# Second attention: eight of twelve probability chunks as high and low float32r parts

### What does this kernel compute?

```python
scale = c ** (-0.5)
k = x @ Wk
v = x @ Wv
q = jnp.einsum('btc,qcd->bqtd', x, Wq)
wei = jnp.einsum('bqtd,bsd->bqts', q, k) * scale
causal = jnp.tril(jnp.ones((t, t), dtype=bool))
wei = jnp.where(causal, wei, -jnp.inf)
wei = jax.nn.softmax(wei, axis=-1)
out = jnp.einsum('bqts,bsd->btqd', wei, v)
out = out.reshape(b, t, -1)
return out @ Wp + bp
```

### What was edited?

For chunks 0, 1 and 4 to 9 (`SPLIT`) ScalarE takes the exponential twice, into float32 `prob` and float32r `prob_hi`; GpSimd subtracts the two into `prob_lo`. `v1r` holds the values' high part, their low part and ones, and `weigh` takes two float32r passes, one for each part of the probabilities. The other four chunks keep the float32 product. `weigh` now follows `scores_T` three chunks behind, across heads, with rings of four buffers. `copy_out` makes one copy of 96 rows into `stage`, and three transfers from SyncE take its parts to `att`, `att_lo` and `sums`; `normalise` adds `att_lo` first. SyncE issues the other transfers of rows as well, in place of GpSimd, and GpSimd's addition for the residual and its gathers are spread between the subtractions. The diff, cut to its core:

```diff
+    RING, LAG = 4, 3
...
-        prob = [sb(f"prob{n}", [P, BANK]) for n in range(3)]
+        v1r = sb("v1r", [P, NT, P], F32R)
+        prob = [sb(f"prob{n}", [P, BANK]) for n in range(RING)]
+        prob_hi, prob_lo = ([sb(f"{part}{n}", [P, BANK], F32R) for n in range(RING)] for part in ("prob_hi", "prob_lo"))
+        stage = [sb(f"stage{n}", [3 * HD, SEQ]) for n in range(2)]
         nmax = sb("nmax", [P, NT])
...
-        att = sb("att", [P, KD, SEQ])
+        att, att_lo = (sb(n, [P, KD, SEQ]) for n in ("att", "att_lo"))
...
+        WHOLE = (2, 3, 10, 11)
+        SPLIT = [c for c in range(NCH) if c not in WHOLE]
+        NS = len(SPLIT)
+
+        TILES_AT = {1: (0, 1), 2: (2,), 3: (3,), 4: (4, 5), 5: (6,), 6: (7,)}
+        GATHER_AT = {0: (0, 1), 1: (2,), 2: (3,), 3: (4, 5), 4: (6,), 5: (7,)}
         NORMALISE_AT = 6
...
+        def wait_scores_read(eng, b, h, c):
+
+            if c in WHOLE:
+                eng.wait_ge(ex, PRIMED + NCH * (HEADS * b + h) + c + 1)
+            else:
+                eng.wait_ge(hi_done, PRIMED + NS * (HEADS * b + h) + SPLIT.index(c) + 1)
...
+            def stack(b, h, earlier=True):
+                if h >= QB:
+                    wait_alone(sp, st_ps, PRIMED + NCH * (HEADS * b + h - QB + 1))
+                elif earlier:
+                    wait_alone(sp, st_ps, PRIMED + NCH * (HEADS * (b - 1) + QB * (HEADS_IN[h] - 1) + h + 1))
+                rows = slice(h % PER * HD, (h % PER + 1) * HD)
+                for r, part in enumerate((q4_hi, q4_hi, q4_lo)):
+                    sp.dma_start(q_rows[h % QB][r * HD:(r + 1) * HD, :].bitcast(F32),
+                                 part[rows, h // PER, :].bitcast(F32)).then_inc(q_in[h % QB], 16)
+            def max_in(b, h):
+                n = HEADS * b + h
+                for r, (row, ready) in enumerate(((nmT_hi, nm_hi), (nmT_lo, nm_lo))):
+                    wait_alone(sp, ready, PRIMED + n + 1)
+                    sp.dma_start(q_rows[h % QB][3 * HD + r:3 * HD + r + 1, :].rearrange("o (t q) -> o t q", q=P).bitcast(F32),
+                                 row[:].bitcast(F32)).then_inc(nm_in[h % QB], 16)
+            def unstage(b, h, half):
+                wait_alone(sp, o_used, PRIMED + HALVES * (HEADS * b + h) + half + 1)
+                rows = slice(h % PER * HD, (h % PER + 1) * HD)
+                cols = slice(half * BANK, (half + 1) * BANK)
+                for r, dst in enumerate((att, att_lo, sums)):
+                    sp.dma_start(dst[rows, h // PER, cols], stage[h % 2][r * HD:(r + 1) * HD, cols]).then_inc(att_in[half][h % 2], 16)
             def sequence(b, earlier, more):
+                if not earlier:
+                    sp.wait_ge(q_lo, PRIMED + 1)
+                    stack(b, 0, False)
+                    stack(b, 1, False)
                 if more:
                     sp.wait_ge(x2_done, PRIMED + b + 1)
                     sp.dma_start(x1[:], tokens(x1_in, b + 1)).then_inc(x1_ld, 16)
+                max_in(b, 0)
                 for h in range(HEADS):
                     n = HEADS * b + h
                     if earlier or h >= 2:
                         sp.wait_ge(compared, PRIMED + n - 1)
                     sp.dma_start(checked[:, h % 2], ffn_weights[:, bass.ds(n * CHECK, CHECK)]).then_inc(check_in[h % 2], 16)
+                    if h + 2 < HEADS:
+                        if h + 2 == PER:
+                            wait_alone(sp, q_lo, PRIMED + KD * b + 2)
+                        stack(b, h + 2, earlier)
+                    if h:
+                        unstage(b, h - 1, 1)
                     if earlier and h == 3:
                         store(b - 1)
+                    if h + 1 < HEADS:
+                        max_in(b, h + 1)
+                    elif more:
+                        wait_alone(sp, q_lo, PRIMED + KD * (b + 1) + 1)
+                        stack(b + 1, 0)
+                    unstage(b, h, 0)
+                if more:
+                    stack(b + 1, 1)
+                unstage(b, HEADS - 1, 1)
...
+            def residue(b, t):
+                if t == 0:
+                    pool.wait_ge(z_done, PRIMED + NT * b)
+                    pool.wait_ge(x2_done, PRIMED + b + 1)
+                ins = nc.gpsimd.tensor_tensor(res[:, t], x2[:, t], bp[:], ALU.add)
+                if t == NT - 1:
+                    ins.then_inc(res_done, 1)
+            def low(b, h, c):
+                n = HEADS * b + h
+                half, t = chunks[c]
+                off = max(0, t - PER * half) * P
+                pool.wait_ge(hi_done, PRIMED + NS * n + SPLIT.index(c) + 1)
+                nc.gpsimd.tensor_tensor(prob_lo[c % RING][:, off:], prob[c % RING][:, off:], prob_hi[c % RING][:, off:],
+                                        ALU.subtract).then_inc(lo_done, 1)
             def sequence(b, earlier, more):
                 for h in range(HEADS):
+                    gathers = [(t, c) for t in GATHER_AT.get(h, ()) for c in range(2)] if more else []
+                    if gathers and h == 0:
+                        wait_alone(pool, rows_ready, PRIMED + b + 2)
+                    for c in SPLIT:
+                        low(b, h, c)
                         if h == 0:
+                            residue(b, SPLIT.index(c))
+                        if gathers and SPLIT.index(c) % 2:
+                            gather(*gathers.pop(0))
+                    assert not gathers
...
+                elif c < 2:
+                    wait_scores_read(pe, b, h - 1, c - 2 + NCH)
                 else:
-                    pe.wait_ge(ex, PRIMED + NCH * n + c - 1)
+                    wait_scores_read(pe, b, h, c - 2)
...
-                pe.wait_ge(ex, PRIMED + NCH * n + c + 1)
                 off = max(0, t - PER * half) * P
-                nc.tensor.matmul(O[half][:, off:], v1[:, t, :], prob[c % 3][:, off:], start=(t == 0), stop=True,
-                                 skip_group_check=(t > 0)).then_inc(pv_ps, 1)
+                if c in WHOLE:
+                    pe.wait_ge(ex, PRIMED + NCH * n + c + 1)
+                    last = nc.tensor.matmul(O[half][:, off:], v1[:, t, :], prob[c % RING][:, off:], start=(t == 0), stop=True,
+                                            skip_group_check=(t > 0))
+                else:
+                    pe.wait_ge(hi_done, PRIMED + NS * n + SPLIT.index(c) + 1)
+                    nc.tensor.matmul(O[half][:, off:], v1r[:, t, :], prob_hi[c % RING][:, off:], start=(t == 0), stop=True,
+                                     skip_group_check=(t > 0))
+                    pe.wait_ge(lo_done, PRIMED + NS * n + SPLIT.index(c) + 1)
+                    last = nc.tensor.matmul(O[half][:, off:], v1r[:, t, :], prob_lo[c % RING][:, off:], start=False, stop=True,
+                                            skip_group_check=True)
+                last.then_inc(pv_ps, 1)
...
                 for h in range(HEADS):
-                    scores_T(b, h, 0)
                     for c in range(NCH):
-                        if c + 1 < NCH:
-                            scores_T(b, h, c + 1)
+                        scores_T(b, h, c)
...
-                        weigh(b, h, c)
+                        if h or c >= LAG:
+                            weigh(b, *divmod(NCH * h + c - LAG, NCH))
+                for c in range(NCH - LAG, NCH):
+                    weigh(b, HEADS - 1, c)
...
-                rows = slice(h % PER * HD, (h % PER + 1) * HD)
                 cols = slice(half * BANK, (half + 1) * BANK)
                 if h == 0 and half == 0:
                     act.wait_ge(pr_ps, PRIMED + NT * b)
-                nc.scalar.activation(att[rows, h // PER, cols], O[half][:HD, :], ACT.Copy)
-                nc.scalar.activation(sums[rows, h // PER, cols], O[half][HD:2 * HD, :], ACT.Copy).then_inc(o_used, 1)
+                act.wait_ge(att_in[half][h % 2], PRIMED + 48 * (HEADS // 2 * b + h // 2))
+                nc.scalar.activation(stage[h % 2][:, cols], O[half][:3 * HD, :], ACT.Copy).then_inc(o_used, 1)
...
-                        if h or c >= 3:
-                            act.wait_ge(pv_ps, PRIMED + NCH * n + c - 2)
-                        nc.scalar.activation(prob[c % 3][:, off:], ST[c % 2][:, off:], ACT.Exp).then_inc(ex, 1)
-                        if c == 1 and h:
+                        if h or c >= RING:
+                            act.wait_ge(pv_ps, PRIMED + NCH * n + c - RING + 1)
+                        nc.scalar.activation(prob[c % RING][:, off:], ST[c % 2][:, off:], ACT.Exp).then_inc(ex, 1)
+                        if c in SPLIT:
+                            nc.scalar.activation(prob_hi[c % RING][:, off:], ST[c % 2][:, off:], ACT.Exp).then_inc(hi_done, 1)
+                        if c == LAG and h:
                             copy_out(b, h - 1, 1)
-                        if c == PER + 2:
+                        if c == PER + LAG:
                             copy_out(b, h, 0)
...
```

(57 more changed lines are left out.)

### What did one profiled run look like?

One profiled execution on the slowest core, in us unless ns is written; L12 is line 12 of the kernel. 1 busy time (PEld: TensorE's weight loads), 2 busy tenths in 40 slices (PEclk: granted clock), 3 DMA queues, 4 the chain that ended last, 5 costly groups with the idle time before them and its releaser, 6 DMA issues. The chain is left out here.

```text
span 2260.9 us, 32665 instructions
## 1 busy us (share of the span) xinstructions
PE 1931.5 (85%) x10598; PEld 1543.1 (68%) x10599; DVE 1276.3 (56%) x2884; ACT 711.2 (31%) x1302; POOL 427.3 (19%) x404
## 2 busy tenths in 40 slices
PE   5988718888888992997997998984999999999996
PEld 4877618888888992555555555543778788788785
DVE  2566526666666566577676677563355355355353
ACT  2332202222222321453552553544222122122121
POOL 0033342222222003412312302101011011011010
PEclk9989859999999996999998999996999999999998
DMA  4112232222222113212321311205200000000000
GB/s 149 57 68 81 69 114 94 74 75 74 74 77 77 40 43 120 76 44 62 88 60 37 95 32 41 73 7 173 74 19 10 10 19 10 9 19 10 10 10 11
DMA packets 75538, 129.13 MB, mean 57 GB/s; under 512 B 9265, under 2 KB 58673, under 8 KB 73777
## 3 DMA queue, kind: packets, MB, share of 16 engines
q1 hardware_dynamic: 51040, 70.76, 9.7%
q0 software_dynamic: 14336, 47.50, 7.1%
q10 hardware_dynamic: 10064, 9.70, 1.2%
HBM read 80.49 MB, written 34.60 MB: 51 GB/s over the span
## 5 line engine op out<-in xcount | busy, mean ns | idle before, releaser
L1591 PE MATMUL mO<-mprob,mv 128*128 128x512 f32 (+3 forms) x768 | 333.3, 523 | 4.5 <-ACT mprob L1718 4.3
L1718 ACT ACTIVATE mprob<-mST 128x512 f32<-128x512 f32 (+3 forms) x384 | 183.3, 490 | 302.7 <-PE mST L1576 214.2
L1248 ACT ACTIVATE eh<-epsH,ebias 128x256 f32<-128x256 f32 x288 | 136.8, 475 | 407.0 <-PE epsH L1212 352.7
L192 PE MATMUL fmm<-fha,fh 128*128 128x512 f32 x1024 | 244.6, 398 | 12.1 <-ACT fh L287 6.6
L1853 DVE TENSOR_REDUCE mnmax<-mS 128x1 f32<-128x128 f32 (+7 forms) x256 | 188.0, 756 | 108.2 <-PE mS L1554 107.7
L192 PE MATMUL fmm<-fhb,fh 128*128 128x512 f32 x1024 | 242.0, 396 | 1.7 <-ACT fh L287 1.7
L1573 PE MATMUL mST<-mq_rows,mk_rows 128*128 128x512 f32 (+3 forms) x384 | 239.9, 635 | 3.0 <-DMA mq_rows<-mnmT_lo 3.0
L192 PEld LDWEIGHTS fmm<-fha,fh 128*128 128x128 f32 x1024 | 192.2, 189 | 64.5 <-ACT fh L287 7.1
L192 PEld LDWEIGHTS fmm<-fhb,fh 128*128 128x128 f32 x1024 | 191.5, 188 | 48.3 <-ACT fh L287 2.2
L327 ACT ACTIVATE fg<-fmm,fscl 128x512 f32<-128x512 f32 x128 | 88.0, 688 | 385.2 <-PE fmm L192 385.2
L277 POOL TENSOR_TENSOR fha<-fg,fha 128x512 fp32r<-128x512 f32 x64 | 82.5, 1290 | 603.9 <-ACT fha L297 603.9
(11 more groups left out here) (277 smaller groups left out, 4092.9 us busy)
## 6 DMA issues: line engine op xcount, KB each, us to landing
first_expert<-expert_weights_dram POOLq DMA_DIRECT2D x8, 2048.0 KB, 8.0
mchecked<-ffn_weights_dram SPq DMA_DIRECT2D x32, 352.0 KB, 3.0
fstaged<-ffn_weights_dram SPq DMA_DIRECT2D x20, 512.0 KB, 3.9
ex<-slots_dram SPq DMA_DIRECT2D x37, 256.0 KB, 2.6
results_dram<-ey ACTq DMA_DIRECT2D x37, 256.0 KB, 2.1
mq_rows<-mq_hi POOLq DMA_DIRECT2D x64, 128.0 KB, 2.6
axs<-xT_dram SPq DMA_DIRECT2D x4, 1024.0 KB, 7.1
axin<-x_dram SPq DMA_DIRECT2D x4, 1024.0 KB, 6.2
```

The costliest lines, as they stand in the source:

```text
L192: last = nc.tensor.matmul(ps, w, rhs[q][:, k, :], start=(k == 0 and q == 0), stop=(k == K - 1 and q == parts - 1))
L1248: nc.scalar.activation(h[:, m % 4], psH[m % 4][:], ACT.Relu, bias=bias[:, b, m:m + 1]).then_inc(h_act, 1)
L1591: nc.tensor.matmul(O[half][:, off:], v1[:, t, :], prob[c % 3][:, off:], start=(t == 0), stop=True, skip_group_check=(t > 0)).then_inc(pv_p ...
L1718: nc.scalar.activation(prob[c % 3][:, off:], ST[c % 2][:, off:], ACT.Exp).then_inc(ex, 1)
```

### How long did it take before?

| | before |
|---|---|
| median of 3 runs | 2261.87 us (2261.5 to 2265.83) |
| profiled execution, its own time | 2262.59 us |
| span of the profile | 2260.9 us |
| PE busy | 1931.5 us (85%) |
| PEld busy | 1543.1 us (68%) |
| DVE busy | 1276.3 us (56%) |
| ACT busy | 711.2 us (31%) |
| POOL busy | 427.3 us (19%) |
| granted TensorE clock, mean | 0.924 |

### Faster or slower?

New time over old: 1.0548, so slower.

| | before | after |
|---|---|---|
| median | 2262.76 us (2261.5 to 2265.83) | 2387.72 us (2383.79 to 2389.66) |
| ratio, 95% interval | | 1.0548 [1.0529, 1.0567] |
| profiled execution, its own time; span | 2262.59; 2260.9 us | 2389.46; 2387.8 us |
| POOL busy | 427.3 us | 662.9 us |
| DVE busy | 1276.3 us | 1402.0 us |

The kernel became 5.5% slower. VectorE writes a head's negated maxima once a head (the rounding into `nmT_hi`), which marks the heads in every trace. Seven such steps make a sequence: before 104.4, 118.8, 118.5 and 110.6 us, after 137.1, 141.4, 141.5 and 107.7 us. So the heads lose 75 us, all in the first three sequences; the three steps from one sequence to the next lose 11.0, 13.3 and 11.2 us; what lies ahead and behind, 16 us. The windows view of before, with the columns of the earlier trace rows: the second sequence's seven steps, then the last five of the last sequence.

The account below looks back on a forecast made before the run. TensorE was taken to set the pace before, ScalarE after, at about 13 us a head. 2262 - 38 (heads) + 10 (what comes back) = 2234 us, range 2200 to 2275 us.

Parts of the forecast that it names:

- A full chunk's product: TensorE, split chunks: two float32r passes take 0.62 us instead of 1.02, 3.0 us less a head, TensorE alone about 11.2 us.
- ScalarE takes over the pace: Heads: second exponentials less two copies add 3.4 us to ScalarE; a head goes from 14.2 to about 13 us.
- The base of 14.2 us a head: Starting length of a head before the change, from the first sequence's eight heads in 114 us.
- GpSimd's subtractions, near 10 us a head: GpSimd: 8 tiles a head at up to 1.29 us; a sequence's head 0 can be GpSimd's, some 3 us each.
- The way to the other side: Heads: subtractions slow row maxima and gathers, every head waits at about 15 us, 2298 us; slower by over 0.2%: chance 0.25.
- About 3 us at a sequence's end: Sequence's end: rows pass through staging transfers, an addition and the value split, costing about 3 us.
- the 38 us forecast: Gain over all heads: 1.2 us a head x 32.
- all that comes back: Losses from GpSimd's head 0 and the sequence's end: 4 x 3 = 12 us or rather less, entered as 10.

### Why was the prediction wrong?

The forecast was 2234 us, faster; measured were 2387.72 us, 5.5% slower. **The cause is GpSimd's subtraction of the low parts**: with it cut to 8 of a chunk's 384 or 512 columns, every wait, product and transfer kept, the kernel took 2260.91 us, 127 us less.

- *A full chunk's product falls from 1.02 to 0.62 us, 3.0 us less a head, so that TensorE alone would need about 11.2 us.* The two passes took 0.40 and 0.39 us and start 0.23 us apart, as forecast. What they save was mis-sized: over the last five heads, which nothing disturbs, TensorE's busy time fell from 73.29 / 5 = 14.7 to 65.85 / 5 = 13.2 us a head. The 1.02 us runs from a pair's start to its end, and the next product starts inside it: in the trace before, 0.46 us into a pair that starts at 1010.47.

```profile
1010.93 0.79 PE L1573 MATMUL mST<-mq_rows,mk_rows 128*128 128x512 f32 x1
```

- *ScalarE takes over the pace at about 13 us a head; 1.2 us a head are won.* The gain came, with heads of 13.8 to 14.0 us against 14.8 to 15.0, but not by this path, and that the number fits is luck. The ring, the lag and the single copy alone, all products left in float32, give 14.4 us, so the split products bring only some 0.6 us of it. The base of 14.2 us a head was 114 us divided by eight heads, which is less than they took. By the records ScalarE did not set the pace: over the same five heads it was busy 53.27 of 69.36 us and waited 15.6 us for TensorE, which was busy 65.85 us and waited 2.4 us for ScalarE (waits of the kernel after):

```profile
PE mST L1628 <- ACT mprob_hi L1786: 2.4, 8, 0.4
```

```profile
ACT mprob L1784 <- PE mST L1631: 13.0, 25, 0.8
ACT mprob L1784 <- PE mST L1628: 2.6, 5, 0.5
```

- *GpSimd's subtractions, near 10 us a head, run alongside; only a sequence's first head can be GpSimd's, some 3 us each.* **This step failed.** The sum itself was right (six subtractions of 1.29 and two of 1.07 us are 9.9 us), but it was set against the length of a head without asking what waits for each subtraction. In the first three sequences heads took 14 to 28 us. GpSimd costs in two ways. TensorE waits for low parts that stand behind gathers and additions in GpSimd's queue (14.1 us in the second sequence). And VectorE's operations with two SBUF inputs, or a plain copy or scalar operation in float32, were held while GpSimd computed: a 128x8 operation took 2.00 us in place of 0.17, the residual's first operation a mean of 2181 ns in place of 467. The row maxima queue behind them, and TensorE waited 15.7 us for maxima in place of 9.8.
- *The way to the other side, 15 us a head and 2298 us, with row maxima slowed and low parts waited for,* came nearer, but was mis-sized: the first three sequences' steps have a mean of 19.6 to 20.2 us. The maxima themselves were not slowed (759 ns, 756 before); what stands ahead of them was. The two ways hang together. Without the wait for low parts, but with VectorE held, 2381.42 us were measured (one run); with VectorE's held operations replaced by ones that run free, but the wait kept, 2342.29 us; with both taken away and GpSimd still subtracting all, 2277.96 us. So the one alone wins 6 us, the other 45, both 110. With the wait for low parts gone, TensorE's wait for maxima in the second sequence grew from 15.7 to 30.0 us; with the hold gone, the wait for low parts was still 12.1 us and the clock 0.77.
- *The clock.* The sum left it out. In the second sequence TensorE stood still for 30 of 141 us at a granted clock of 0.76, before for 12.6 of 118.8 us at 0.94. The same 446 recorded products took 111.39 us in the kernel after and 91.30 us at 0.95 with narrow subtractions. So of the 36.1 us between these two kernels in that sequence's seven steps, 20.1 are products that took longer at the lower clock, and 16.0 are waits. Where VectorE's held operations were replaced, the wait for low parts cost nearly all in this way: TensorE stood still about 18 us there with that wait and without it, but its products took 112.71 us at 0.77 with it and 92.53 us at 0.92 without. With it, the time went in 16 waits for low parts and 2 for maxima; without it, in 2 waits for maxima, the longest 9.9 us, and 12 short ones for ScalarE. Why the clock was lower with the wait was not tested.
- *About 3 us at a sequence's end.* Mis-sized: the step from one sequence to the next grew by 11.0 to 13.3 us, and by 6.4 to 7.6 with no split and no subtraction at all. Which part of staging, addition and value split makes these was not tried. This is a second reason why 2234 us was out of reach: with narrow subtractions the heads' steps of all four sequences are 42 us shorter than before, near the 38 us forecast, but the three steps between sequences are 23 us longer together, and what lies ahead of the heads and behind them is 14 us longer, where the forecast had 10 us for all that comes back.

The hold was to be read in the trace before: the timeline there has a 128x8 copy that lasts as long as GpSimd's addition beside it, where another took 0.16 us.

```profile
1059.50 0.16 DVE L1767 COPY mrows_now<-row 128x8 int32 x1
1059.75 4.49 POOL L1494 TENSOR_TENSOR mres<-mx,mbp 128x2048 f32<-128x2048 f32 x1 [2.23 <-DVE mz L1838]
1059.79 4.48 DVE L1768 COPY mweight_now<-weight 128x8 f32 x1
```

The Trainium skill, page "SBUF — State Buffer", section "Who interferes with whom", says that a VectorE instruction with two SBUF inputs contends with a GpSimd instruction that reads SBUF, and that for copies in certain fast modes whoever issues first gets the shared ports and the other "fully blocks". Both traces agree: 4.48 us beside 4.49, and 2.00 in place of 0.17.

### What carries over to other kernels?

Before work goes to an idle engine, ask of each piece who waits for it and what stands ahead of it in that engine's queue; a sum below the stage's length is not enough. With GpSimd, look through VectorE's queue for operations with two SBUF inputs or plain float32 copies ahead of something that TensorE waits for, and look in the trace at hand for such an operation that lasts as long as GpSimd's beside it. When one wait is removed and the time stays, remove its neighbour too before the first is acquitted. And compare the busy time of the engine that sets the pace, not only its waits: here 20 of the 36 us that the subtractions cost in a sequence were the same products at a lower granted clock.

### What was not expected of the hardware?

A held operation can sit through a whole run of GpSimd instructions: the residual's lasted 4.94 us beside four subtractions of 4.69 us together (timeline of the kernel after).

```profile
953.54 4.69 POOL L1545 TENSOR_TENSOR mprob_lo<-mprob,mprob_hi 128x512 fp32r<-128x512 f32 x4
953.58 4.94 DVE L1842 SCALAR_TENSOR_TENSOR mx<-my,mweight_now,mx 128x256 f32<-128x256 f32 x1
```

Reductions of one SBUF input (400 ns where two of them stood in place of the residual's operations, beside the same subtractions) and reductions from PSUM (759 ns, 756 before) were not held; nor were reciprocals (1742 ns, 1741 before).
